# Queries padded by DMA, one logarithm later on ScalarE, and another last chunk, in an eight-core attention and MLP layer

**Profile.** The page is one execution under the profiler, slowest core; times in us unless marked ns, Lnnn a source line. Parts: engine busy times, 40 slices in busy tenths (PEclk is TensorE's granted clock), DMA queues, the critical chain, the costliest instruction groups (busy, mean ns, idle before and its releaser), DMA issues.

```text
span 681.7 us, 18462 instructions; the slowest of 8 cores (679.7 to 681.7 us)
## 1 busy us (share of the span) xinstructions
PE 637.4 (94%) x5972; PEld 446.4 (65%) x5972; DVE 522.6 (77%) x868; ACT 381.8 (56%) x901; POOL 347.3 (51%) x477
## 2 busy tenths in 40 slices
PE   2999799999999999999999999999999999999784
PEld 1685476777767677775757676776767677675442
DVE  4314878787778989989787778777788989977874
ACT  2344257556564756556464756657574755647444
POOL 4000535636246976858590221625256885898600
PEclk9999999999999999999999999999999999999695
DMA  8999812533435362442646362452435153213323
GB/s 189 168 166 202 132 32 47 98 108 93 121 44 148 60 129 63 93 118 40 156 64 124 81 139 63 95 125 51 140 61 154 37 120 98 66 60 33 94 43 127
DMA packets 110507, 67.87 MB, mean 100 GB/s; under 512 B 97679, under 2 KB 97807, under 8 KB 110416
## 3 DMA queue, kind: packets, MB, share of 16 engines
q1 hardware_dynamic: 104688, 57.71, 37.3%
q0 software_dynamic: 5728, 8.98, 8.9%
HBM read 35.29 MB, written 16.78 MB: 76 GB/s over the span
## 4 chain that ended last, share of the span: by engine, by line
PE 67%; DVE 15%; issue 7%; ACT 4%; DMA 4%; DVEq 1%; SPq 0%; POOL 0%; ACTq 0%; another core or an unknown queue 0%; POOLq 0%
PE p_job L908 29%; PE p_job L924 10%; PE p_job L998 10%; PE p_sc L939 6%; PE p_o L959 3%; DMA s_wqkv<-wqkv 3%; PE p_o L989 3%; DVE s_pm L455 3%; DVE s_ebuf L447 3%; PE p_job L1070 2%; DVE s_x L474 2%; DVE s_qZ L434 2%; DVE s_xn L420 1%; DVE s_bs L409 1%; ACT s_hid L741 1%
## 5 line engine op out<-in xcount | busy, mean ns | idle before, releaser
L381 POOL TENSOR_TENSOR s_tmp<-s_vaug,s_sct 128x264 bf16<-128x264 bf16 x248 | 164.4, 696 | 169.8 <-PE p_o L989 167.4
L908 PE MATMUL p_job<-s_xT,s_wqkv 128*128 128x256 bf16 x2048 | 242.6, 273 | 3.0 <-DMA s_xT<-s_xn 1.1
L455 DVE TENSOR_TENSOR s_pm<-s_pm,s_mask 128x512 bf16<-128x512 bf16 (+1 forms) x256 | 146.2, 574 | 93.6 <-ACT s_pm L693 91.0
L908 PEld LDWEIGHTS p_job<-s_xT,s_wqkv 128*128 128x128 bf16 x2048 | 194.7, 98 | 28.2 <-issue 4.8
L693 ACT ACTIVATE s_pm<-p_sc 128x512 bf16<-128x512 f32 (+1 forms) x256 | 147.9, 580 | 58.7 <-PE p_o L959 51.0
L361 POOL TENSOR_TENSOR s_x<-s_x,s_bpb 128x256 f32<-128x256 f32 x128 | 103.7, 843 | 122.8 <-DVE s_bpb L560 67.0
L924 PE MATMUL p_job<-s_wqkv,s_xT 128*128 128x512 bf16 x512 | 120.7, 379 | 2.4 <-DVE s_x L474 1.5
L998 PE MATMUL p_job<-s_wproj,s_oT 128*128 128x512 bf16 x496 | 117.8, 381 | 1.5 <-DMA s_oT<-s_obuf 1.5
L939 PE MATMUL p_sc<-s_qZ,s_kT 128*128 128x256 bf16 x496 | 97.2, 276 | 0.2 <-ACT s_pm L693 0.2
L666 ACT ACTIVATE s_qT<-p_job,s_col 128x256 bf16<-128x256 f32 x128 | 53.6, 470 | 66.2 <-PE p_job L908 62.7
L959 PE MATMUL p_o<-s_vaug,s_pm 128*128 128x66 bf16 x992 | 71.9, 194 | 8.1 <-DVE s_pm L455 4.2
(11 more groups left out here) (102 smaller groups left out, 545.5 us busy)
## 6 DMA issues: line engine op xcount, KB each, us to landing
s_x<-x SPq DMA_DIRECT2D x32, 512.0 KB, 4.9
y<-s_x SPq DMA_DIRECT2D x31, 512.0 KB, 3.7
s_wqkv<-wqkv POOLq DMA_DIRECT2D x3, 2048.0 KB, 35.2
s_wproj<-wproj POOLq DMA_DIRECT2D x1, 2048.0 KB, 64.3
s_xT<-s_xn SPq DMA_TRANSPOSE x59, 3.1
s_bpb<-bproj SPq DMA_DIRECT2D x1, 512.0 KB, 15.4
y<-s_x SPq DMA_DIRECT2D x2, 256.0 KB, 2.4
s_oT<-s_obuf SPq DMA_TRANSPOSE x31, 3.1
```

The lines of the kernel that those rows point to most:

```text
L381: pool.tensor_mul(far_set(t, j, w0, 4 * SLOT), vaug[:, v0 + w0:v0 + w0 + 4 * SLOT], view(sct, (t % TPC) * 48 + j * 16 + 4 * g, (1, 4), (0, ...
L455: dve.tensor_tensor(pm[:, p0:p0 + w], pm[:, p0:p0 + w], mask[:, 0:w], OP.min).then_inc(m_mask)
L908: t = pe.matmul(b[:, k * CH:(k + 1) * CH], wqkv[:, w:w + 128], xT[:, x0:x0 + CH], start=(k == 0 and d == 0), stop=(k == 1 and d == NDC - 1))
```

**Timings so far.**

| what | value |
|---|---|
| time, median of 3 runs | 686.31 us (685.5 to 755.37) |
| profiled execution: its own time, its span | 683.58 us, 681.7 us |
| TensorE matmuls busy | 637.4 us (94%) |
| VectorE, ScalarE, GpSimd busy | 522.6, 381.8, 347.3 us |
| hardware DMA queue | 104688 packets, 37.3% of 16 engines |
| padding copies of VectorE (L434) | 64 of 64x1024, 409 / 424 / 943 ns (min, median, max) |

**Reference program.**

```python
q, k, v = split_heads(layernorm(x) @ W_qkv + b_qkv)        # 16 heads of 64, T = 2048, C = 1024
attn = softmax(where(fenwick_mask(T), q @ k.T * 64**-0.5, -inf))
x = x + (attn @ v) @ W_proj + b_proj
s = layernorm(x) @ Win + bin_                               # 64 channels
h = relu(s[..., None] * W1 + b1)                            # 16 per channel
x = x + (einsum('btmh,mh->btm', h, W2) + b2) @ Wout + bout
```

**Change tried.** Queries: from the second chunk on the padded layout is written by two DMAs a tile in SyncE's queue instead of two VectorE copies; each has 64 partitions with eight runs of 256 bytes. The tile's first pair stands ahead of the transpose of the chunk's first output tile, the second behind the two transposes of the normalised input. TensorE's scores and ScalarE's next copy of Q wait for those DMAs.

ScalarE, step 15: the logarithm and exponential for the second layer norm come after the copies of V and of the MLP's result.

Last chunk: two of its four V jobs move from the chunk before it into its own steps; the last two tiles keep their three far sets apart in other buffers, TensorE adds all three and GpSimd does not sum two of them beforehand; the last but one output transpose goes to a buffer of its own; three of four output jobs of the MLP use the attention's PSUM banks, free by then; both tiles' hidden layer is shared by ScalarE and VectorE; norms, residuals and jobs come in another order.

```diff
+FARV = [sum(len(far_of(u)) + (len(far_of(u)) == 3 and u < NTL - 2) for u in range(t)) for t in range(NTL + 1)]
...
+        late = [("V", NIDX - 1, 2), ("V", NIDX - 1, 3)]
+        jobs += [j for j in order if 0 <= j[1] < NIDX and j not in late]
     z = NIDX - 1
-    jobs += [("WO", z - 2, j) for j in range(4)] + [("PJ", z - 1, 2), ("PJ", z - 1, 3), ("PJ", z, 0), ("PJ", z, 1)]
-    jobs += [("WI", z - 1, 0), ("PJ", z, 2), ("PJ", z, 3), ("W2", z - 1, 0), ("WO", z - 1, 0), ("WO", z - 1, 1)]
-    jobs += [("WI", z, 0), ("WO", z - 1, 2), ("WO", z - 1, 3), ("WI", z, 1), ("W2", z, 0), ("WO", z, 0), ("WO", z, 1)]
+    jobs += [("WO", z - 2, 0), ("WO", z - 2, 1), ("V", z, 2), ("WO", z - 2, 2), ("V", z, 3), ("WO", z - 2, 3)]
+    jobs += [("PJ", z - 1, 2), ("PJ", z - 1, 3), ("PJ", z, 0), ("PJ", z, 1), ("WI", z - 1, 0), ("PJ", z, 2), ("PJ", z, 3)]
+    jobs += [("W2", z - 1, 0), ("WI", z, 0), ("WO", z - 1, 3), ("WI", z, 1), ("W2", z, 0), ("WO", z, 0), ("WO", z, 1)]
...
+            if t == NTL - 3:
+                return (bpb[:, :].bitcast(BF16), xn1, xT)[j][:, w0:w0 + w]
+            return qT[:, w0:w0 + w] if j == 2 else ebuf[:, j * VA_W + w0:j * VA_W + w0 + w]
...
+            if k == "WO" and c == NIDX - 2 and j < 3:
+                return po[:, j * 512:(j + 1) * 512]
...
+            def pad_q(c, i):
+
+                z0 = i * NDC * 256
+                sp.wait_ge(m_qe, 8 * c + 8)
+                sp.wait_ge(m_sc, 8 * (TPC * (c - 1) + i + 1))
+                for k in range(2):
+                    p = slice(64 * k, 64 * k + 64)
+                    dst = qZ[p, z0:z0 + NDC * 256].rearrange("p (d z q) -> p d z q", d=NDC, z=2)[:, :, k, :]
+                    src = qT[p, :].rearrange("p (d i q) -> p d i q", d=NDC, i=TPC)[:, :, i, :]
+                    sp.dma_start(dst, src).then_inc(m_qz[i], 16)
...
+                pad_q(n + 1, 0)
                 o_t(TPC * n)
                 if ahead:
                     for i in range(TPC):
                         x1_t(n + 2, i)
+                pad_q(n + 1, 1)
...
-            o_t(NTL - 2)
+            sp.wait_ge(m_on, NTL - 1)
+            sp.dma_start_transpose(view(tmp, 0, (128, NDC), (1, 128)), obuf[:, 0:C]).then_inc(m_ott, 16)
...
+                        elif t == NTL - 2:
                             pool.wait_ge(m_fa, FART[t - 1])
+                        elif t == NTL - 1:
+                            for i in range(TPC):
+                                pool.wait_ge(m_qz[i], 32 * (NIDX - 1))
...
-                if len(offs) == 3:
+                if len(offs) == 3 and t < NTL - 2:
...
-                        pad_q(TPC * (n + 1))
...
-                    if s == 15 and nxt:
-                        pad_q(TPC * (n + 1) + 1)
...
+            def hidden_half(i):
+
+                dve.wait_ge(m_wie, z + i + 1)
+                for ic in range(4, 8):
+                    h0 = ic * CH + i * 128
+                    dve.tensor_scalar(hid[:, h0:h0 + 128], sdup[:, i * 128:(i + 1) * 128], col[:, W1 + ic:W1 + ic + 1],
+                                      col[:, B1 + ic:B1 + ic + 1], OP.mult, OP.add).then_inc(m_hd)
+                for ic in range(4, 8):
+                    h = hid[:, ic * CH + i * 128:ic * CH + (i + 1) * 128]
+                    dve.wait_ge(m_hd, 8 * i + ic - 3)
+                    dve.tensor_scalar(h, h, 0.0, None, OP.max).then_inc(m_hd)
...
             ln2_norm(t - 2)
+            resid1(t - 1, 0)
             o_norm(t)
-            resid1(t - 1, 0)
-            last_copy(0, view(qT, 512, (128, 4), (1, 128)))
+            last_copy(0, view(tmp, VA_W + 512, (128, 4), (1, 128)))
             resid1(t - 1, 1)
+            resid1(t, 0)
             ln2_norm(t - 1)
-            resid1(t, 0)
             resid1(t, 1)
+            ln2_norm(t)
             resid2(z - 1, 0)
-            ln2_norm(t)
             resid2(z - 1, 1)
             last_copy(1, view(xT2, 4 * CH + 128, (CH, 4), (1, 128)))
+            dve.wait_ge(m_w2, z)
+            hidden_half(0)
             resid2(z - 1, 2)
             resid2(z - 1, 3)
-            resid2(z, 0)
-            resid2(z, 1)
-            dve.wait_ge(m_wie, z + 2)
-            for ic in range(4, 8):
-                dve.tensor_scalar(hid[:, ic * CH + 128:ic * CH + 256], sdup[:, 128:256], col[:, W1 + ic:W1 + ic + 1],
-                                  col[:, B1 + ic:B1 + ic + 1], OP.mult, OP.add).then_inc(m_hd)
-            for ic in range(4, 8):
-                h = hid[:, ic * CH + 128:ic * CH + 256]
-                dve.wait_ge(m_hd, ic - 3)
-                dve.tensor_scalar(h, h, 0.0, None, OP.max).then_inc(m_hd)
-            resid2(z, 2)
-            resid2(z, 3)
+            hidden_half(1)
+            for j in range(4):
+                resid2(z, j)
...
-                    act.wait_ge(m_pad, TPC * c)
+                    act.wait_ge(m_pad, TPC)
+                    if c > 1:
+                        for i in range(TPC):
+                            act.wait_ge(m_qz[i], 32 * (c - 1))
...
-                        ln2_rstd(TPC * n)
-                        if nxt:
+                        if n + 1 < NIDX - 1:
                             v_copy(n + 1, 3)
                         if prev:
                             g_channels(n - 1)
+                        ln2_rstd(TPC * n)
...
+                if s in (3, 6):
+                    v_copy(z, 2 + s // 6)
             ln2_rstd(t - 2)
+            last_copy(0, view(tmp, VA_W, (128, 4), (1, 128)))
             s_copy(z - 1)
-            last_copy(0, view(qT, 0, (128, 4), (1, 128)))
-            hidden(z - 1, 0)
-            hidden(z - 1, 1)
+            for ic in range(2):
+                hidden(z - 1, ic)
             ln2_rstd(t - 1)
             for ic in range(2, 8):
                 hidden(z - 1, ic)
+            ln2_rstd(t)
             g_copy(z - 1)
-            ln2_rstd(t)
             s_tile(z, 0)
             act.wait_ge(m_w2, z)
+            last_copy(1, view(xT2, 128, (CH, 4), (1, 128)))
             hidden_tile(z, 0, 0, 4)
-            last_copy(1, view(xT2, 128, (CH, 4), (1, 128)))
-            hidden_tile(z, 0, 4, 8)
             s_tile(z, 1)
+            hidden_tile(z, 1, 0, 2)
             act.wait_ge(m_wo, 4 * z)
             g_tile(z, 0)
-            hidden_tile(z, 1, 0, 4)
+            hidden_tile(z, 1, 2, 4)
...
-                    pe.wait_ge(m_pad, t + 1)
+                    if t < TPC:
+                        pe.wait_ge(m_pad, t + 1)
+                    else:
+                        pe.wait_ge(m_qz[t % TPC], 32 * (t // TPC))
...
-                n = min(2, len(far_of(t)))
+                n = min(2 if t < NTL - 2 else 3, len(far_of(t)))
...
+                    m = pe.matmul(b[:, :], tmp[:, VA_W + d * 128:VA_W + (d + 1) * 128],
...
-                    if i == 0 or ic < 4:
-                        pe.wait_ge(m_h, 8 * (c + i) + ic + 1)
+                    if ic < 4:
+                        pe.wait_ge(m_h, 8 * c + 4 * i + ic + 1)
                     else:
-                        pe.wait_ge(m_hd, ic + 1)
+                        pe.wait_ge(m_hd, 8 * i + ic + 1)
...
+            scores(S + 3)
+            v(z, 2)
+            pv(S)
+            scores(S + 4)
+            pv(S + 1)
+            scores(S + 5)
             w_out(z - 2, 2)
-            scores(S + 3)
-            for s in range(4):
-                pv(S + s)
-                scores(S + s + 4)
+            pv(S + 2)
+            scores(S + 6)
+            v(z, 3)
+            pv(S + 3)
+            scores(S + 7)
             w_out(z - 2, 3)
             pv(S + 4)
             scores(S + 8)
...
             scores(S + 9)
             pv(S + 6)
             pv(S + 7)
+            far_add(t - 1)
             scores(S + 10)
-            far_add(t - 1)
+            proj(t - 2, 0)
             scores(S + 11)
-            proj(t - 2, 0)
-            scores(S + 12)
-            pv(S + 8)
-            pv(S + 9)
-            scores(S + 13)
             proj(t - 2, 1)
-            pv(S + 10)
-            pv(S + 11)
-            scores(S + 14)
-            pv(S + 12)
-            scores(S + 15)
-            for s in range(13, 16):
+            for s in range(8, 12):
+                pv(S + s)
+                scores(S + s + 4)
+            proj(t - 1, 0, tmp)
+            for s in range(12, 16):
                 pv(S + s)
             far_add(t)
-            proj(t - 1, 0)
-            proj(t - 1, 1)
-            w_in(z - 1)
+            proj(t - 1, 1, tmp)
             pe.wait_ge(m_exp, 8 * NTL)
             pe.wait_ge(m_on, t + 1)
             last_transposes(0, obuf, 0)
+            w_in(z - 1)
             last_proj(0)
             last_proj(1)
             w_2(z - 1)
-            w_out(z - 1, 0)
-            w_out(z - 1, 1)
+            for j in range(3):
+                pe.wait_ge(m_w2e, z)
+                pe.matmul(po[:, j * 512:(j + 1) * 512], gaug[:, (j // 2) * 128:(j // 2 + 1) * 128],
+                          wout[:, (j % 2) * 512:(j % 2 + 1) * 512], start=True, stop=True).then_inc(m_wo)
```

(54 more changed lines are left out.)

**Predicted.** TensorE was taken to bound the kernel. About 2 us from padding and logarithm together and about 5 us from the end made about 7 us, so 679.5 us was expected, between 673 and 686.5.

**Effect.** The kernel needs nearly the same time, 0.45% less.

The changed kernel took 683.11 us (median of 7 runs, 680.33 to 683.79) against 685.65 us before; the ratio is 0.9955, 95% interval 0.9934 to 0.9976. That is 0.45%, or 3.1 us. The ratio compares means, 685.44 and 682.34 us, and leaves out the one slow run of 755.37 us. The slowest core's span went from 681.7 to 679.2 us.

A forecast was written before the change was run, and what follows sets the result against it.

The forecast's parts named there:

- TensorE bounds the middle, and VectorE's copies are off the path: 128 to 600 us: TensorE busy 465.38 of 472 us; taking some 27 us from VectorE brings at most 6.6 us.
- 2 us from the padding and the logarithm together: Padding copies off VectorE and ScalarE's logarithm moved behind the copies at step 15: together a 2 us gain.
- the new DMAs come early enough: Padding DMAs: second tile's pair issued several jobs before needed, first pair some steps before; no separate size given.
- The strongest way to slower: SyncE's queue: padding packets delay the output transpose, one 3.1 us landing in each of 15 chunks; about 726 us.
- 5 us from the last chunk: Last chunk: moved V jobs, a steadier clock and a faster tail together give about 5 us.
- The three gains of 2, 1 and 2 us: Last chunk: 2 us from moved V jobs, about 1 from the clock, another 2 from the tail.
- the far sets' cost: Last chunk's tail: three far sets added by TensorE take back less than 1 us.
- The moved V jobs: Two V jobs of 1.73 us put into the last chunk's idle time: 2 of the 3.5 us counted as gain.
- The clock: End of kernel: a fuller TensorE keeps its clock, so projection halves (2.52 against 1.74 us) give about 1 us back.
- The tail: End of kernel: two engines on the hidden layers and more banks give another 2 us.

**Why the prediction was right in direction and half off in size.**

**The main cause.** The kernel got 3.1 us faster because the new last chunk brought about 4.7 us, and the padding DMAs gave back about 1.7. With the new last chunk alone the kernel took 0.9932 of the time before (0.9919 to 0.9946), with the padding by DMA alone 1.0025 (1.0015 to 1.0035); the product, 0.9957, agrees with the measured 0.9955. The profiled executions show the same signs in larger sizes: about 7 us gained from the 29th tile to the end, and 2.7 us lost by the third.

**TensorE bounds the middle, and VectorE's copies are off the path: right.** From 128 to 600 us TensorE was busy for 465.38 us before and 465.45 after, of 472, while VectorE lost 28 us of work. Between the starts of the third and the 29th tile's normalisation the cores took 506.5 us before and 506.2 after, in the median. The short waits for which the prediction gave 2 us did go: 2.3 us for the MLP's result and 1.5 us for VectorE's residual on the profiled core. TensorE waited 3.7 us for transposes of the normalised input in place of 1.1, and 1.0 us for VectorE's normalisation of the output.

**2 us from the padding and the logarithm together: wrong, and this is the term that was mis-sized.** The padding alone cost 1.7 us in place of a gain. The logarithm's new place did end TensorE's waits for the MLP's result (1.0 to 2.9 us from 128 to 600 us in every core of the three kernels with the old place, none in the five with the new one), but in the middle other waits took their room. At the start of the last chunk TensorE waited 1.1 us for the MLP's result with the new last chunk alone, and 0.2 or less in the changed kernel; in the whole time no gain or loss of the logarithm could be measured. The step that failed is "the new DMAs come early enough". It looked at who needs the padded queries; they do come early enough, as on the profiled core TensorE never waited for them, ScalarE for 1.5 us in all and GpSimd once for 2.8. It did not price what stands behind the DMAs in SyncE's queue. In the first chunk SyncE is held until about 71 us, as the program has it wait for the projection's weights ahead of its next loads of x; when it is let go it issues two loads, two padding DMAs and the first output transpose in that order. In the median of the eight cores the transpose was issued at 72.90 us, 71.54 before, and landed after 7.3 us, 6.2 before. TensorE's wait for it grew from 1.5 to 3.0 us on the profiled cores (from none to 2.7 us over the eight cores to 2.2 to 4.5), and the clock fell behind the wait, so that the first projection half took 3.40 us where the next took 1.75. With only the order of padding and transpose exchanged, the third tile started 2.1 us earlier, the landing took 5.7 us and the kernel 0.9929 of the time before.

The Trainium skill ("DMA: Bandwidth & Descriptors", Issuing engines are not separate DMA queues) calls the sequencer's time to start a DMA "usually small relative to the DMA itself". The trace agrees for one DMA: the padding's median issue was 0.62 us beside 3.0 us to landing. But two of them in a row ahead of a transfer on the path, 1.66 us on the profiled core, were not small.

**The strongest way to slower: the right mechanism with the wrong count.** The output transpose was named as what the padding would hold up, one landing of 3.1 us in each of 15 chunks. It was held up in the first chunk, by a later issue (1.4 us) and a longer landing (1.1 us, 7.3 after 6.2), both in the median of the cores. From 85 to 625 us TensorE waited for that transpose only once on the profiled core, for 0.7 us ahead of 623.9 us, and the middle shows no loss.

**5 us from the last chunk: right as a sum (4.7), less so in its parts.** The three gains of 2, 1 and 2 us make 5 only with the far sets' cost, under 1 us, left out; that cost was not measured by itself. The moved V jobs were counted at 2 us: 2.5 us were saved ahead of the 30th tile's normalisation, about 0.9 of it, by the waits, with the help of the logarithm's new place. Putting the jobs back cost 1.0 us of the whole, with intervals that overlap. The clock was counted at 1 us: from 640 to 650 us its grant rose from 0.68 to 1.00, and the projection half that had taken 2.52 us took 1.73. From 660 to 670 us it stayed lowered on four of the eight cores (0.70 to 0.80), where before all eight had it (0.77 to 0.97). The tail was counted at 2 us: from the last normalisation to the end 4.4 us were saved (27.6 to 23.1). VectorE's half of the last hidden layer ahead of the residuals is one part of that: with it put back behind two residuals that stretch took 25.7 us and the whole 1.7 us more. How much the earlier half of the last but one projection gives by itself stays open: putting it back cost 3.3 us, but in that run VectorE's new order made the last normalisation wait for it.

**What to carry to other kernels.**

Work that goes from a compute engine to a DMA queue pays in that queue's order: look at which transfer on the path stands behind it at the moment when the queue is released with several things to do, most of all in the first round, and put the transfer that is waited for first. Taking work from an engine that isn't the bound gains nothing; here 28 us of it gave nothing in 472 us, and the short waits that went were replaced by others, so a wait that is removed is worth only what the next one leaves of it. In a tail where engines wait for each other in turn, an engine's program order is worth more than its load: do first what another engine waits for, and sums that only the store needs after it.

**What was not expected of the hardware.**

A wait of 3.0 us of TensorE was followed by a projection half at the lower clock: eight matmuls in 3.40 us, the next eight in 1.75. So the half at the lower clock cost 1.65 us, about as much again as the wait had grown on the profiled cores (1.5 us). The steps behind took some of it back: in the median of the cores the wait was 2.5 us longer, and the second tile's normalisation started 2.1 us late, the third's 2.7.

In the last chunk the lower clock went from one place and stayed at another. From 640 to 650 us all eight cores were at 0.66 to 0.75 before and are at 0.94 to 1.00 after; twenty microseconds on, the profiled core of the kernel after is at a lower clock (PEclk third from the end):

```profile
660.00:670.00 10.00, 7.28 (x44) 4.45 (x43) 6.97 (x18) 6.25 (x16) 0.00 (x0) 0.72 0.26 79
```

Three of the eight cores show that fall there (0.70 to 0.73) and take 24.2 to 24.8 us from the last normalisation to the end; four kept 1.00 until 670 us and the last 0.80, and these five take 22.7 to 23.3.
